# Merge stage: where a chunk's transposes stand among the matmuls of the projection

**Profiler page.** One profiled execution on the slowest core, in us unless ns is written; L12 is line 12 of the kernel. 1 busy time (PEld: TensorE's weight loads), 2 busy tenths in 40 slices (PEclk: granted clock), 3 DMA queues, 4 the chain that ended last, 5 costly groups with the idle time before them and its releaser, 6 DMA issues.

```text
span 1861.0 us, 26560 instructions
## 1 busy us (share of the span) xinstructions
PE 1839.8 (99%) x9290; PEld 1229.8 (66%) x9290; DVE 1471.7 (79%) x2529; ACT 1072.0 (58%) x1895; POOL 1087.2 (58%) x415
## 2 busy tenths in 40 slices
PE   8999999999999999999999999999999999999998
PEld 7888886555555455555555545777888888888886
DVE  7455766887888788878887888897797897888977
ACT  4232224666666666666666785766565655655655
POOL 1000004889998899889988998773333433433333
PEclk9999999999999999999999999999999999999999
DMA  7758547644223554342234223992012011110110
GB/s 280 259 206 244 201 160 183 131 86 87 63 65 90 115 114 114 86 112 62 64 67 92 103 86 103 315 327 71 24 45 69 23 45 34 57 45 23 46 46 24
DMA packets 119317, 203.21 MB, mean 109 GB/s; under 512 B 11207, under 2 KB 42951, under 8 KB 118599
## 3 DMA queue, kind: packets, MB, share of 16 engines
q1 hardware_dynamic: 119196, 201.73, 37.7%
HBM read 126.63 MB, written 79.69 MB: 111 GB/s over the span
## 4 chain that ended last, share of the span: by engine, by line
PE 92%; DVE 3%; POOL 2%; DMA 2%; ACT 1%; issue 1%; SPq 0%; DVEq 0%; POOLq 0%; ACTq 0%
PE att_sm L229 15%; PE att_st L953 13%; PE att_o L967 12%; PE prj_pj L613 11%; PE att_sm L1850 10%; PE att_st L1850 10%; PE att_den L987 5%; PE att_sm L1870 3%; PE att_o L1870 3%; PE att_den L1870 3%; PE att_st L1870 3%; PE prj_pj L652 1%; PE att_sm L652 1%; POOL mrg_rstd L1403 1%; PE att_sm L1539 1%
## 5 line engine op out<-in xcount | busy, mean ns | idle before, releaser
L236 DVE TENSOR_REDUCE att_mx<-att_sm 128x1 f32<-128x512 f32 x1024 | 626.0, 680 | 142.6 <-PE att_sm L229 142.6
L877 ACT ACTIVATE att_probs<-att_st 128x512 f32<-128x512 f32 x1024 | 521.9, 604 | 256.7 <-PE att_st L953 253.3
L841 POOL TENSOR_TENSOR att_psum<-att_probs 128x2048 f32<-128x2048 f32 x95 | 435.4, 4583 | 112.6 <-ACT att_probs L877 112.5
L1697 POOL TENSOR_TENSOR ffn_a<-ffn_a,ffn_v 128x512 f32<-128x512 f32 x128 | 219.1, 1712 | 370.9 <-DVE ffn_v L1710 370.9
L229 PE MATMUL att_sm<-att_ks,att_qs 96*128 96x512 f32 x1024 | 430.4, 422 | 1.1 <-DVE att_mx L236 1.0
L953 PE MATMUL att_st<-att_qs,att_ks 98*128 98x512 f32 x1024 | 390.3, 403 | 2.4 <-ACT att_probs L877 1.8
L229 PEld LDWEIGHTS att_sm<-att_ks,att_qs 96*128 96x128 f32 x1024 | 192.5, 188 | 183.0 <-issue 88.0
L837 POOL TENSOR_TENSOR att_psum<-att_psum,att_probs 128x2048 f32<-128x2048 f32 x64 | 294.2, 4596 | 9.5 <-POOL att_psum L837 0.5
L967 PE MATMUL att_o<-att_probs,att_vg 128*32 128x512 f32 x2048 | 245.7, 597 | 0.0
L953 PEld LDWEIGHTS att_st<-att_qs,att_ks 98*128 98x128 f32 x1024 | 190.7, 189 | 73.7 <-ACT att_probs L877 32.0
L1646 ACT ACTIVATE ffn_g<-ffn_v,mrg_lower_bias 128x512 f32<-128x512 f32 x128 | 92.8, 725 | 226.1 <-DVE ffn_v L1710 223.2
(11 more groups left out here) (202 smaller groups left out, 3026.2 us busy)
## 6 DMA issues: line engine op xcount, KB each, us to landing
att_qs<-q_hi SPq DMA_DIRECT2D x64, 256.0 KB, 10.0
att_ks<-k_hi SPq DMA_DIRECT2D x32, 512.0 KB, 10.4
prj_xt<-in_x SPq DMA_DIRECT2D x8, 1024.0 KB, 11.6
k_hi<-prj_kh SPq DMA_DIRECT2D x8, 1024.0 KB, 4.8
k_lo<-prj_kl SPq DMA_DIRECT2D x8, 1024.0 KB, 7.0
v<-prj_vt SPq DMA_DIRECT2D x8, 1024.0 KB, 4.3
att_qs<-q_lo SPq DMA_DIRECT2D x32, 256.0 KB, 8.8
att_ks<-k_lo SPq DMA_DIRECT2D x16, 512.0 KB, 15.2
```

The source lines that it names most:

```text
L236: nc.vector.tensor_reduce(self.mx2[h % 2][:, i // SB, i % SB:i % SB + 1], self.sm_ps[i % RING][:], AX_X, ALU.max).then_inc(self.sm_read, 1)
L841: nc.gpsimd.tensor_tensor(total[:], probs[:, e % PS], probs[:, e % PS + 1], ALU.add).then_inc(sum_done, 1)
L877: nc.scalar.activation(probs[:, s % PS, j], st_ps[(GH * s + j) % SCORES % RING][:], ACT.Exp, scale=SCALE).then_inc(exp_done, 1)
L1697: nc.gpsimd.tensor_tensor(a[:, b], a[:, b], v[:, b], ALU.subtract).then_inc(f_done, 1)
```

**Old kernel.**

- median of 3 runs: 1864.91 us
- the profiled execution: 1862.8 us, its span 1861.0 us
- PE busy: 1839.8 us (99%)
- DVE busy: 1471.7 us (79%)
- ACT busy: 1072.0 us (58%)
- POOL busy: 1087.2 us (58%)
- merge: its first projection matmul, and the end of the transposes of chunk 14: 1144.8 us, 1253.2 us
- merge: DVE's waits for PE's projections: 2.5 us, 2 times
- merge: POOL's waits for xn, ACT's waits for xn: 19.2 us, 24.5 us

**Task.**

```python
x = x + tanh(g_x) * attention(layernorm(x), ctx, ctx, w_q, ..., w_o, b_o)   # 16 heads; out @ w_o.T + b_o
x = x + tanh(g_f) * ffn(layernorm(x), w1, b1, w2, b2)                       # 512 -> 2048 -> 512, piecewise-linear gelu on a grid
```

**Patch.**

`project(n)` now issues `transposes(n - 2)` between its two sums, for n of 2 and above, and the weight norms behind the transposes of chunk 6. The outer loop is `project(n)` for all n, and then the transposes of chunk 14. Before, `transposes(n - 1)` stood between `project(n)` and `project(n + 1)`. The other engines' programs stay as they are.

```diff
     def _(pe):
         def project(n):
+
             pe.wait_ge(mg.o_lo_done, n + 1)
...
             if n >= 2:
                 pe.wait_ge(mg.x2_done, TT * (n - 1))
             for t in range(TT):
+                if t == 1 and n >= 2:
+                    transposes(pe, n - 2)
+                    if n - 1 == mg.NORMS_AT:
+                        weight_norms()
                 rows = slice(t * P, (t + 1) * P)
...
-        project(0)
         for n in range(NCH):
-            if n >= 1:
-                transposes(pe, n - 1)
-            if n == mg.NORMS_AT:
-                weight_norms()
-            if n + 1 < NCH:
-                project(n + 1)
+            project(n)
+        transposes(pe, NCH - 2)
```

**Forecast.** VectorE and GpSimd were taken to set the merge's pace, 6.73 us a chunk, and the change to close a 6.95 us loop. Start 1.9, pace near 2, norms and load 1, less 0.6: +4.3, 1869.0 us, range 1864.8 to 1872.5.

**Outcome.** New time over old: 1.0024, so close to no change.

The kernel became a little slower: 1868.45 us (median of 12 runs, 1866.50 to 1871.58) against 1863.18 us for the kernel before (12 runs, 1862.03 to 1868.03). The ratio is 1.0024, with a 95% interval of 1.0016 to 1.0031: some 4.5 us more. It isn't the quotient of the two medians, which lie 5.3 us apart.

What follows compares the result with a forecast made beforehand.

Steps and rivals of the forecast that it cites:

- sum of +4.3 us: Whole kernel: start 1.9 us, pace near 2, norms and last share's load maybe 1, less 0.6 coming back.
- main cause: Merge: ScalarE copies transposes n ahead of rounding operand n+3, which closes a loop once a chunk, 6.95 us against 6.73.
- slower: Outcome for the whole kernel, given a chance of 0.54.
- within 0.2%: Outcome for the whole kernel, given a chance of 0.42.
- hidden waits: Merge: TensorE's waits for the rows, which half a projection would hide, aren't on the pace-setting loop; nothing is gained.
- The start: First transposes come 2.8 us later; copy, rounding, low part and next rows are delayed by 1.9 us.
- The pace: Merge: a loop of 6.95 us against 6.73 costs 0.2 us in each of some nine chunks, near 2 us.
- ScalarE's squares of the weights: Merge: the four chunks with weight squares on ScalarE already take about 7.1 us, so no added cost is counted there.
- The norms and the end: Merge: the weight norms and the last share's load may add 1 us.
- the last share's load: Merge: it waits for a copy, and with the weight norms may add 1 us.
- The 0.6 us that was to come back after the norms: Merge: VectorE's wait after the weight norms, 0.6 us, the only time that can come back.

**Why the prediction was right.**

**The outcome.** It was slower: 1868.45 us, where 1869.0 us and a range of 1864.8 to 1872.5 had been forecast, and a sum of +4.3 us, where the ratio of 1.0024 is some 4.5 us. The direction and the size hold, and the main cause is the one that was named. That the numbers lie so close is in part luck: terms of the sum were mis-sized in opposite directions, and the forecast started from 1864.91 us, the median of three runs, where twelve give 1863.18. The interval of 0.16% to 0.31% also reaches to both sides of the 0.2% that parted "slower" from "within 0.2%".

**The main cause.** ScalarE copies a chunk's transposes out of PSUM before it rounds the operand of a later projection. With the transposes between the two sums of projection n+2, that rounding, the low part that VectorE makes from it, and the first sum that needs the low part, all wait for transposes that are half a projection later; and the next transposes wait for that first sum. The trace after shows it as the chain that ended last, 6.88 us a turn, and near the forecast in its terms: the first sum takes 3.00 us where 2.85 were put, transposes and copies 1.61 where 1.64, rounding 0.96 where 1.06, the low part 1.24 where 1.26. With the new order kept and only ScalarE's two operations exchanged, the kernel took 1863.54 us against 1863.04 for before, ratio 1.0003 with an interval of 0.9993 to 1.0012: none of the cost is left that can be measured. The same exchange on the kernel before gave 1864.42 us, ratio 1.0006, so it is no gain of its own.

**It is a loop, not a single delay.** In the changed kernel the chain goes round it from the first transposes at 1163.16 us to those at 1253.98, thirteen turns: twelve of 6.84 to 6.95 us, and the one with the weight norms of 8.08. With the transposes another 12 matmuls later the chunks followed each other at 9.6 us where TensorE had its full clock, 2.7 us more in every turn, and the kernel took 1923.03 us. With the exchange on ScalarE added, that same kernel fell to 1869.70 us.

**Nothing to gain from hidden waits: right.** It was forecast that TensorE's waits for the rows were not on the loop that set the pace, which was VectorE's and GpSimd's 6.73 us a chunk. The kernel with the new order and ScalarE's exchange shows this: eight of its fourteen steps from one chunk's rows to the next's are 6.73 us, as before, and its time is that of before. Taking the transposes out from between two projections earned nothing.

**The start: right, and partly given back.** 1.9 us were forecast for the first transposes coming later. The step from chunk 0's rows to chunk 1's grew from 6.21 to 8.25 us, by 2.04. The step after it was shorter than before, 6.25 against 6.74, which leaves 1.55 us.

**The pace: the term was mis-sized.** A turn of 6.95 us was forecast, and 6.84 to 6.95 was measured, against 6.73. But "0.2 us in each of some nine chunks, near 2 us" was not what it cost. From chunk 8 to 12 the four steps together grew by 0.70 us (27.65 against 26.95). From chunk 2 to 7 the five steps together shrank by 0.65 us (34.55 against 35.20). There the prediction put the longer steps of the kernel before, about 7.1 us, down to ScalarE's squares of the weights. Its chain shows another cause: from 1168 to 1196 us ScalarE isn't on it, and a load of x, 7.00 us on its way, holds GpSimd's bias and power and so the rows. Two steps, 7.24 and 7.05 us, have this load in them:

```profile
1184.31 7.00 DMA mrg_xt<-in_x
...
1191.44 1.41 POOL mrg_xt L1212 x2
...
1193.95 1.70 POOL mrg_rstd L1403
...
1196.24 0.55 DVE mrg_xn L1501
```

The changed kernel computes the same squares in steps of 6.84 to 7.02 us, and no load is on its chain there. GpSimd's waits for loads of x fell in the merge from 2.0 us to 0.8, and ScalarE's for the loaded shares of weights from 9.4 to 1.3; why the loads land in time there wasn't isolated. So in place of 2 us the pace cost 0.05 in sum.

**The norms and the end: under-sized.** 1 us was forecast for both together. The step at the weight norms grew from 7.30 to 8.00 us, as TensorE puts 1.6 us of norms between the transposes and the second sum, and the next first sum waits for that. The last two steps grew by 1.13 us (15.02 against 13.89). The prediction had the last share's load, which waits for a copy, as the cause; the trace after has ScalarE waiting 0.19 us at most for a load in those two steps. In place of it the later copies themselves stand ahead of the last three roundings of shares, the feed-forward's first operand and its low parts, and these ahead of the last rows:

```profile
1253.98 0.45 PE att_o L1520 x4
...
1256.01 1.15 ACT mrg_w_hi L1426 x2
1257.16 0.53 ACT ffn_x_hi L1350
1257.71 0.58 DVE ffn_x_lo L1354
...
1258.92 1.01 DVE mrg_xn L1501 x2
```

That this part comes from the same queue order is argued and not shown, as the exchange on ScalarE left 14.83 us of the 15.02. Norms and end together cost 1.83 us. The 0.6 us that was to come back after the norms did not: VectorE's waits for projections were 2.5 us before and are 3.1 us now.

**A small term that was missing.** Ahead of chunk 14's transposes TensorE now idles 2.37 us, where it was 0.58. Its granted clock behind them is 0.55 from 1261 to 1264 us (2.4 GHz is 1, and 1.2 GHz is one half), and the first 24 matmuls of the feed-forward stage take 7.14 us in place of 5.61. From chunk 14's rows to the end of the span it is 610.28 us, 0.36 over before's 609.92. The changed kernel with ScalarE's exchange, with a pause of 2.86 us and 7.15 us for those matmuls, has 610.38, and three kernels without the drop have 609.74 to 609.77. So most of the 1.5 us doesn't reach the end. By the measured parts of this one pair of executions the sum is 1.55 + 0.05 + 1.83 + 0.36 = 3.8 us.

The rows of that drop, granted clock third from the end:

```profile
1257.00:1261.00 4.00, 1.63 (x12) 1.21 (x11) 3.29 (x6) 2.21 (x6) 1.50 (x2) 1.00 0.26 92
1261.00:1264.00 3.00, 3.00 (x10) 2.30 (x9) 2.73 (x7) 1.41 (x4) 2.81 (x4) 0.55 0.63 227
```

The Trainium skill's page "TensorE: Matmul & The Clock Gate", section "What's actually happening", says that a monitor sets the engine's clock by how busy it has recently been; this trace agrees, with 0.55 after a pause of 2.37 us, and so does the kernel with the transposes another 12 matmuls later, with 0.80 over 25 us that hold pauses of about 3 us. The tail of the attention does not fit it: there the granted clock was 0.75 over 10 us in which TensorE was busy for 9.78, and 1.00 before the change with 9.56, so how busy the engine was is not all that such a drop hangs on.

That ScalarE's rounding stands still behind a copy whose transposes aren't ready is seen in the trace: ScalarE waits 1.92 us for the first transposes, and rounds right after the copies. The same page, section "Architectural detail: the array is 16× 32×32, not 1× 128×128", states that ScalarE's and VectorE's queues are taken strictly in order; the trace agrees, and the exchange of the two instructions alone brought the time back from 1868.45 to 1863.54 us.

**What to carry to other kernels.**

Before work is moved later on an engine, follow what it releases: if an in-order engine has a later operand's preparation queued behind the consumer of the moved work, the move can close a loop that was open, and every turn then lasts as long as this loop once it is longer than the pace of the others. Measure that loop as a sum of rows (here 6.95 us forecast, 6.88 seen, against 6.73), and look first at whether an exchange on the in-order engine opens it again. Waits of an engine that the pace doesn't hang on, here TensorE's for the rows, are no gain to be had.

**What was not expected of the hardware.**

- Late transposes cost more than their lateness once TensorE idles: with the transposes another 12 matmuls later it paused for about 3 us in each turn, its granted clock was 0.80 over 25 us, and a first sum of 12 matmuls took 4.38 us in place of 3.0. The kernel took 17 us more than the upper end of what had been expected from the loop alone (1923 against 1906, one run).
- The clock also fell without such a pause. In the attention's tail of the changed kernel it was 0.75 from 1130 to 1140 us, where TensorE was busy 9.78 of 10 us, and 0.83 in three other kernels of this study, that with the transposes 6 matmuls earlier among them; the trace of before has 1.00 there. It cost 3.3 us of that profiled execution.
- The merge keeps its transfers busy. In the changed kernel with ScalarE's exchange the DMA engines are busy 0.94 of the time from 1150 to 1250 us, at 320 GB/s. With the transposes 6 matmuls earlier than the change puts them, the median load of x took 6.9 us from issue to landing, against 6.0 both before and after the change, and GpSimd waited 3.7 us for such loads, against 2.0 and 0.8. As that kernel has a DMA share of only 0.91, the share alone doesn't say when loads land late; the cause stays open.

The last point in a row (changed kernel with ScalarE's exchange; granted clock, DMA share and GB/s at the end):

```profile
1150.00:1250.00 100.00, 99.36 (x543) 81.34 (x541) 85.76 (x168) 66.18 (x121) 78.03 (x59) 1.00 0.94 320
```
